# Eight projections by seven block products each, their sums on VectorE, and a new order of the edge scatters

## The edit

Each projection's weights, inputs and outputs are cut into halves: output features (chunks m and m + 4 form a pair), input features, and tokens (192 columns each). Of the 32 pairs of the eight layers, 31 are computed as seven products of four matmuls with 192 columns each (Winograd's form of Strassen's scheme) in place of 16 matmuls with 384 columns; pair 0 keeps `chunk_T`. The sums of the inputs (four of 128 x 768, for layers 0, 6 and 7, reused where the input is the same) and of the weights (four of 128 x 512 for each pair, one of them in place in the ring) are made on VectorE, which also evicts five of the eight partial results of a pair; ScalarE evicts three. Softplus works in halves, with the absolute value on ScalarE; `dedup` runs in parts between the pairs. The chunks of a pair stand next to each other in the stream. The loops of VectorE and ScalarE over the layers become straight code. GpSimd writes the edges in groups of eight columns, first the weights of a group to their two tables, then its counts to theirs; the counts of the last two of six groups come after the weight tables have been fetched, and the count tables are fetched later, for use later.

```diff
+            def product(to, w_, x_, start, stop, done):
+                for k in range(KH):
+                    last = pe.matmul(to[:, 0:HN], w_(k), x_(k), start=(start and k == 0), stop=(stop and k == KH - 1),
+                                     skip_group_check=True)
+                last.then_inc(done, 1)
...
+            def product_1(layer, i):
...
+                product(pair_banks_of(i)[0], chunk(2 * i, 0), x_part(layer, 0, 0), True, False, W.products)
+            def product_6(layer, i, ex):
...
+                pe.wait_ge(W.w_summed, 4 * j - 1)
...
+                product(pair_banks_of(i)[1], w_sum(ex, i, 1), x_sum(layer, 1), True, False, W.products)
+            def pair(layer, i, ex, next_layer=None, next_ex=None):
...
+                product(c, chunk(r + 1, 0), x_sum(layer, 0), True, False, W.products)
+                pe.wait_ge(W.put, right_begun(j))
+                product(b, w_sum(ex, i, 0), x_sum(layer, 2), False, False, W.products)
+                pe.wait_ge(W.kept, both_kept(j))
+                product(a, chunk(r, 1), x_part(layer, 1, 0), False, True, W.products)
+                if next_layer is not None:
+                    product_1(next_layer, (i + 1) % 4)
+                pe.wait_ge(W.put, lower_begun(j))
+                pe.wait_ge(W.w_summed, 4 * j)
+                product(c, w_sum(ex, i, 2), x_part(layer, 1, 1), False, True, chunk_used)
+                if next_layer is not None:
+                    product_6(next_layer, (i + 1) % 4, next_ex)
+                pe.wait_ge(W.put, c22_out(j))
+                product(b, chunk(r + 1, 1), x_sum(layer, 3), False, True, chunk_used)
...
-            with pe.Fori(0, 5) as layer:
-                layer_A(layer)
...
+            with pe.Fori(1, 4) as layer:
+                for i in range(4):
+                    pair(layer, i, ex0, layer if i < 3 else layer + 1, ex0)
...
+            def sum_w(j):
...
+                if j > 2:
+                    v.wait_ge(W.products, p7_of(j - 2))
+                    v.wait_ge(W.products, p6_of(j - 2))
+                tt(ex[:, 0], upper[:, 0:512], lower[:, 0:512], ALU.subtract).then_inc(W.w_summed, 1)
+                tt(lower[:, 0:512], lower[:, 0:512], lower[:, 512:1024], ALU.add).then_inc(W.w_summed, 1)
+                v.wait_ge(W.w_summed, 4 * j - 2)
+                tt(ex[:, 1], lower[:, 0:512], upper[:, 0:512], ALU.subtract).then_inc(W.w_summed, 1)
+            def sum_w_last(j):
...
+                tt(ex[:, 2], ring[:, j % 4 * 2, 512:1024], ex[:, 1], ALU.subtract).then_inc(W.w_summed, 1)
...
+            def begin_right(j):
+                to, sc_ = part_of(j, 0, 1)
+                v.wait_ge(W.products, p6_of(j))
+                v.wait_ge(W.kept, first_kept(j))
+                stt(to, pair_banks_of(j)[1][:, 0:HN], sc_, kept_first[:, 0], ALU.mult, ALU.add).then_inc(W.put, 1)
...
+            def softplus(n, part):
...
+                if part == 0:
+                    v.wait_ge(sp_out, 2 * n + 1)
+                    ts(tmp[0], tmp[1], 1.0, None, ALU.add).then_inc(sp_in, 1)
+                    v.wait_ge(sp_in, 3 * n + 1)
+                    v.wait_ge(sp_out, 2 * n + 2)
+                    step(stt(tmp[0], tmp[0], -1.0, tmp[1], ALU.add, ALU.subtract))
...
+            for j in range(1, LASTP + 1):
+                layer, i = divmod(j, 4)
+                begin_lower(j)
+                put_c22(j)
+                if j + 2 <= LASTP:
+                    sum_w(j + 2)
+                if j < 3:
+                    dedup(0, 1, (j - 1,))
+                if 4 < j < 25:
+                    dedup((j - 1) // 4, (j - 1) % 4 // 2, ((j - 1) % 2,))
...
+                put_c12(j)
+                if j < LASTP:
+                    begin_right(j + 1)
+                if j + 2 <= LASTP:
+                    sum_w_last(j + 2)
+                put_c21(j)
+                if 1 <= layer < 5 and i:
+                    softplus(layer - 1, i - 1)
...
+                if layer > 5:
+                    divide_values(j - 24)
...
-            for n in range(ET // 2):
-                if n % GT_ == 0:
-                    pool.wait_ge(spots_ready, 2 * (n // GT_) + 2)
-                lo, hi = n, ET // 2 + n
-                put(w_lo, kidx, wts, lo, w_lo_put, n)
-                put(w_hi, kidx, wts, hi, w_hi_put, n)
-                put(n_lo, ridx, count, lo, n_lo_put, n, compute_op=ALU.add)
-                put(n_hi, ridx, count, hi, n_hi_put, n, compute_op=ALU.add)
+            for g in range(4):
+                put_weights(g)
+                put_counts(g)
+            put_weights(4)
+            put_weights(5)
+            pool.wait_ge(sp_in, 14)
+            table_in(mask[:], w_lo, w_lo_put)
+            table_in(late_w.rearrange("p (b n) -> p b n", b=NB), w_hi, w_hi_put)
...
+            put_counts(4)
+            put_counts(5)
...
+            pool.wait_ge(W.put, c21_out(LASTP))
+            table_in(CT[:], n_lo, n_lo_put)
+            pool.wait_ge(av_taken, HP)
+            table_in(late_n.rearrange("p (b n) -> p b n", b=NB), n_hi, n_hi_put)
```

More of the change, by code:

```diff
@@ L80 @@
 TP0 = 2 * NB
[L81 to L84, removed]
+T_LN2 = TP0 + 2
 T_LN3 = T_LN2 + 2 * NB
@@ L87 @@
 T_FE = T_Q + 8
+LAYERS = 8
+LASTP = 4 * LAYERS - 1
+HN = N // 2
+KH = KB // 2
 D_W = NB - 1
@@ L136, in __init__, with p1_of, p6_of, p5_of @@
         self.turn = over and sem(tag + "turn")
+class ProductSems:
+    def __init__(self, sem):
+        self.x_summed = sem("x_summed")
+        self.w_summed = sem("w_summed")
+        self.products = sem("products")
+        self.kept = sem("kept")
+        self.put = sem("put")
+def p1_of(j):
+    return 5 * j - 4
+def p6_of(j):
+    return 5 * j - 3
+def p5_of(j):
+    return 5 * j - 2
+def p7_of(j):
+    return 5 * j - 1
+def p2_of(j):
+    return 5 * j
+def right_begun(j):
+    return 1 if isinstance(j, int) and j == 1 else 5 * j - 5
+def lower_begun(j):
+    return 5 * j - 3
+def c22_out(j):
+    return 5 * j - 2
+def c12_out(j):
+    return 5 * j - 1
+def c21_out(j):
+    return 5 * j if isinstance(j, int) and j == LASTP else 5 * j + 1
+def first_kept(j):
+    return 3 * j - 2
+def both_kept(j):
+    return 3 * j - 1
+def c11_out(j):
+    return 3 * j
 class Chain:
@@ L245, in YN, with pair_home, x_of, pair_x_sums @@
             return Y[:, s, :].rearrange("p (b d) -> p b d", b=NB)
+        def pair_home(layer):
+            return (0, 1, 2, 3, 4, 5, 0, 3)[layer]
+        def x_of(layer):
+            return YT(layer - 3) if isinstance(layer, int) and layer > 5 else xnT
+        def pair_x_sums(layer):
+            return x_sums[isinstance(layer, int) and layer == 6]
+        def pair_w_sums(j):
+            return w_sums[j >= 20][:, j % 2]
+        def pair_banks_of(j):
+            return bank[0:3] if j % 2 else bank[3:6]
         landed = [sem(f"landed{r}") for r in range(SLOTS)]
@@ L401, in load @@
                 sp.dma_start(ring[:, r, :], stream[c]).then_inc(landed[r], 16)
-            for r in range(2):
+            for r in range(4):
                 load(r, r)
@@ L407, in _ @@
                 sp.dma_start(table.rearrange("(p m) a -> p (m a)", p=P), blank).then_inc(filled, 16)
-            for r in range(2, SLOTS):
+            for r in range(4, SLOTS):
                 load(r, r)
@@ L578, in _, with put_weights, put_counts @@
             pool.wait_ge(filled, 64)
-            pool.wait_ge(wts_ready, 1)
-            for n in range(ET // 2):
-                if n % GT_ == 0:
-                    pool.wait_ge(spots_ready, 2 * (n // GT_) + 2)
-                lo, hi = n, ET // 2 + n
-                put(w_lo, kidx, wts, lo, w_lo_put, n)
-                put(w_hi, kidx, wts, hi, w_hi_put, n)
-                put(n_lo, ridx, count, lo, n_lo_put, n, compute_op=ALU.add)
-                put(n_hi, ridx, count, hi, n_hi_put, n, compute_op=ALU.add)
+            pool.wait_ge(setup_ready, 2)
+            def put_weights(g):
+                pool.wait_ge(spots_ready, 2 * g + 2)
+                for n in range(GT_ * g, GT_ * g + GT_):
+                    put(w_lo, kidx, wts, n, w_lo_put, n)
+                    put(w_hi, kidx, wts, ET // 2 + n, w_hi_put, n)
+            def put_counts(g):
+                for n in range(GT_ * g, GT_ * g + GT_):
+                    put(n_lo, ridx, count, n, n_lo_put, n, compute_op=ALU.add)
+                    put(n_hi, ridx, count, ET // 2 + n, n_hi_put, n, compute_op=ALU.add)
             def table_in(dst, table, done):
@@ L759, in _, with evict_T @@
[L759 to L766, removed]
-            act.wait_ge(mixs_ready, 8)
[L768 to L774, removed]
+            def evict_T(m, b):
+                act.wait_ge(chunk_used, 1 + m // KH)
+                act.activation(Y[:, 0, m * N:(m + 1) * N], bank[b][:, 0:N], ACT.Identity,
+                               bias=sbias[:, m:m + 1], scale=scale[:, m:m + 1]).then_inc(t_evicted, 1)
@@ new lines, in keep_first @@
+            def keep_first(j):
+                layer, m = divmod(j, 4)
```

(247 more changed lines are left out.)

115 lines of the change are left out of this document (41 added, 74 removed).

## The program it belongs to

```python
# L0 mix                                 # L0 gnn
q, k, v = proj(Wq, bq), proj(Wk, bk), proj(Wv, bv)
q = softplus(q / scale); k = softplus(k / scale)
kv = cumsum(k[..., :, None] * v[..., None, :], axis=2)
...
q = x @ wq.T + bq;  k = x @ wk.T + bk;  v = x @ wv.T + bv
q2 = q @ wiq.T + biq;  k2 = k @ wik.T + bik;  v2 = v @ wiv.T + biv
mask = full((N, N), -inf).at[src, dst].set(softplus(edge_type_weights)[edge_type - 1])
...
attn = softmax(einsum('hnd,hmd->hnm', q2, k2) * scale + mask[None])
# L1 gnn: sums over edges src -> dst, so a pair counts as often as it has edges
h_prime = segment_sum(e[:, None] * h[dst], src, num_segments=N)
```

## Baseline

| | before |
|---|---|
| median of 3 runs | 1027.94 us (1027.44 to 1028.08) |
| span of the profiled execution | 1024.8 us |
| TensorE matmul busy | 1001.6 us (98%) |
| TensorE weight load busy | 539.2 us (53%) |
| VectorE busy | 370.4 us (36%) |
| ScalarE busy | 203.3 us (20%) |
| GpSimd busy | 308.7 us (30%) |
| mean granted TensorE clock | 1.000 |
| chain that ended last | TensorE 89%; `chunk_T`'s matmuls 36% of the span |

### One profiled run, no edit

How to read it: one execution, slowest core, us unless ns; L and a number is a source line. 1 busy time by engine, 2 the same in 40 slices (tenths; PEclk the granted TensorE clock), 3 DMA queues, 4 the chain that set the end, 5 groups by cost and what they waited for, 6 DMA issues and landing times.

```text
span 1024.8 us, 10403 instructions
## 1 busy us (share of the span) xinstructions
PE 1001.6 (98%) x3591; PEld 539.2 (53%) x3591; DVE 370.4 (36%) x1030; ACT 203.3 (20%) x416; POOL 308.7 (30%) x241
## 2 busy tenths in 40 slices
PE   5999999999999999999999999999999999999998
PEld 4555555555555544554456655644444455447433
DVE  6033563046300045840226111045203048667514
ACT  3123221111111115850012121121101110101320
POOL 2788887878888850000000000020000000000000
PEclk9999999999999999999999999999999999999999
DMA  9756546454544471003136989881532304729996
GB/s 326 201 86 160 128 103 151 100 136 101 126 102 101 103 236 62 1 21 103 52 118 229 341 318 360 300 312 42 185 102 100 100 21 154 273 91 327 361 365 242
DMA packets 63421, 172.76 MB, mean 169 GB/s; under 512 B 22176, under 2 KB 22912, under 8 KB 63248
## 3 DMA queue, kind: packets, MB, share of 16 engines
q1 hardware_dynamic: 38800, 146.56, 42.5%
q0 software_dynamic: 20528, 14.06, 8.2%
q10 hardware_dynamic: 4048, 11.59, 3.1%
HBM read 160.22 MB, written 11.95 MB: 168 GB/s over the span
## 4 chain that ended last, share of the span: by engine, by line
PE 89%; DVE 3%; issue 3%; DMA 3%; ACT 1%; POOL 0%; ACTq 0%; DVEq 0%; POOLq 0%
PE bank L1058 36%; PE bank L1069 16%; PE bank L1045 9%; PE bank L1306 6%; PE bank L1633 3%; PE bank L1652 3%; PE bank L1521 3%; PE bank L1331 3%; PE bank L1159 2%; PE bank L1476 2%; PE bank L1677 1%; PE bank L1242 1%; PE bank L1145 1%; DMA ys<-Y 1%; DMA k<-in_c 1%
## 5 line engine op out<-in xcount | busy, mean ns | idle before, releaser
L1058 PE MATMUL bank<-xnT,ring 128*128 128x384 f32 x896 | 292.4, 487 | 1.2 <-ACT xnT L719 1.2
L1058 PEld LDWEIGHTS bank<-xnT,ring 128*128 128x128 f32 x896 | 169.6, 190 | 121.7 <-issue 3.6
L611 POOL DMA_INDIRECT Y<-xs,idx x8 | 7.7, 958 | 495.3 <-DMA xs<-Y 245.9
L557 POOL DMA_INDIRECT n_lo<-count,ridx x48 | 83.3, 1735 | 17.0 <-issue 13.7
L557 POOL DMA_INDIRECT n_hi<-count,ridx x48 | 81.5, 1698 | 17.5 <-issue 13.4
L1069 PE MATMUL bank<-ring,Y 128*128 128x512 f32 x192 | 83.9, 595 | 0.0
L1069 PE MATMUL bank<-ring,xnT 128*128 128x512 f32 x192 | 82.7, 592 | 0.0
L1058 PE MATMUL bank<-Y,ring 128*128 x256 | 82.7, 486 | 0.0
L1306 PE MATMUL bank<-ring,Y 128*128 128x352 f32 x256 | 77.4, 460 | 0.0
L743 ACT ACTIVATE Y<-bank,sbias,scale 128x384 f32 (+1 forms) x48 | 32.2, 670 | 202.3 <-PE bank L1058 179.3
L1058 PEld LDWEIGHTS bank<-Y,ring 128*128 128x128 f32 x256 | 48.6, 190 | 33.9
(11 more groups left out here) (358 smaller groups left out, 1099.3 us busy)
## 6 DMA issues: line engine op xcount, KB each, us to landing
ring<-in_stream SPq DMA_DIRECT2D x144, 512.0 KB
ring<-in_up SPq DMA_DIRECT2D x32, 704.0 KB, 5.9
Y<-in_stream SPq DMA_DIRECT2D x16, 512.0 KB, 8.9
G<-in_stream SPq DMA_DIRECT2D x16, 512.0 KB, 6.4
ring<-in_dn SPq DMA_DIRECT2D x7, 1024.0 KB, 6.0
rows<-keys SPq DMA_DIRECT2D x10, 512.0 KB
ys<-Y ACTq DMA_DIRECT2D x9, 512.0 KB, 7.6
xnT<-in_stream SPq DMA_DIRECT2D x6, 512.0 KB, 11.2
```

Source lines behind the costliest of these rows:

```text
L557: pool.indirect_dma_start(table, bass.IndirectOffsetOnAxis(ap=at[:, e:e + 1], axis=0), what[:, e:e + 1], None, **how).then_inc(done, 16)
L1058: last = pe.matmul(bank[to][:, 0:N], ring[:, r, k * P:(k + 1) * P], rhs(k), start=(k == 0), stop=(k == KB - 1))
```

## On the chip

Slower: a run takes 1.5% more time than it did.

The kernel takes 1043.0 us (median of 4 runs, 1040.82 to 1047.74) against 1027.69 us of the kernel before beside it: 1.0148 times as long, 95% interval 1.0124 to 1.0172. The profiled execution's span went from 1024.8 to 1039.0 us. It is slower, although TensorE's matmul time fell from 1001.6 to 970.1 us: TensorE now idles for 43 us in one place.

What follows compares the result with a forecast made beforehand. TensorE was taken as the limit in the eight projections: 40 us saved, less 10 to 16 us of VectorE stall, leaves 24 to 30 us; with a few us more taken off, 1004 us, range 991 to 1020.

Steps and rivals of the forecast that it cites:

- the reordered scatters: GpSimd's edge writes: taking the last 32 count writes out of the mask's way, to have the mask there earlier.
- may cost part of the lead: GpSimd's writes alternating between two tables, not four, each waiting for the one before; a few us more taken off.
- 40 us of TensorE work saved: Projections: a pair's matmuls fall from 10.26 to 8.97 us on TensorE, so 31 pairs save 40 us.
- 10 to 16 us of stall by VectorE: Projections: VectorE's load, program order and wait for the logarithm stall 2 to 4 us a layer, 10 to 16 in all.
- 8.7 us of work for 9.0 us of TensorE: VectorE's load for a pair of layers 1 to 4, against TensorE's time for that pair, before any wait.
- The comparisons: Four VectorE comparisons in a pair of layers 1 to 4, put at 1.7 us of that pair's load.
- The strongest way to a slower time: VectorE's order and product waits hold pairs over 10.3 us, and the mask comes too late: about 1036 us; slower 0.10.

## Looking back

### Why the prediction was wrong

The main cause: the projections became 31.0 us shorter (335.5 to 304.5 us), but the attention mask, made from tables that GpSimd writes, came 14.5 us later (first score read at 396.45 in place of 381.95 us), and TensorE stood 43.3 us before the third score. With 128 of the 160 writes that the mask needs put back in rounds over four tables, and nothing else changed, the wait went and the kernel took 995.5 us, against 1043.0 us of the change and 1027.8 us of the kernel before. In the change the last of these writes ended 16.6 us later than before (376.8 against 360.2 us): they started 20.2 us later, and at 2.06 in place of 1.74 us each the 160 took 52 us longer, while 32 fewer gave back 56 us.

- *That the reordered scatters would bring the mask earlier, and that alternating between two tables "may cost part of the lead", a few us.* This is the step that failed: the mask came not earlier but 14.5 us later, and in place of a few us the wait for it took 43.3 us, more than the products had saved. The prediction saw the mechanism and did not size it. A round of four tables leaves about 6.25 us from one write to the next one to the same table; a round of two leaves 2.5 us for weights (twice 0.96 us and 0.3 us of issue) and 3.7 us for counts (twice 1.55 and 0.3). Up to the mask, the trace after gives as median time from issue to landing 2.5 us for one weight table and 4.4 us for one count table, so 63 of the 160 writes found the one before not landed and waited, 90.3 us in all, where before 7 of 192 had waited 7.4 us. The Trainium skill ("DMA: Bandwidth & Descriptors", "Anatomy of one DMA — SWDGE (gpsimd) path") puts about 2.0 us of fixed cost on a DMA issued by GpSimd, most of it the receipt that the write has landed; the shortest landing seen here, 2.1 us, agrees. Two tables were enough where landings were as short as that: from 359 to 377 us, with TensorE and VectorE idle and a DMA share of 0.02, writes to the weight tables landed in 2.1 us and followed each other every 1.26 us without a wait, where from 46 to 358 us the median landing at one weight table was 2.7 us. Whether the idle engines or the missing weight stream made it short is not shown.
- *Nothing was said of when the writes start.* They start 20.2 us later, because the comparison that gives the first indices stands behind the block sums. With the comparison and the making of the edge weights put back in front of the sums the kernel took 1034.7 us, 8 us less than the change: the last weight write moved by only 5.9 us, as GpSimd then waited 9.5 us for the next group of keys and 8.7 us more for writes to the same table.
- *Nothing was said of how much lead the mask had.* The trace of before has it: with the first score read from 381.95 us on, which takes 1.1 us, the third score could have begun at 383.06 us and was due at 385.36 us, a lead of 2.3 us. So without an earlier mask a TensorE stage shorter by 31 us could save no more than those 2.3 us; this follows from the times, and no run had the block products with the mask at its old time. With every write in the order of the kernel before, and the block products and the late start kept, the first score was read at 396.45 us and the kernel took 1042.9 us, both as in the change.
- *40 us of TensorE work saved.* Nearly right: eight records of 192 columns take 1.30 us, 162.5 ns each and not 160, so a pair takes 9.1 us against 10.26 us, and 31 pairs save 36 us. One wait of 2.2 us for a product of queries and keys on VectorE, and a lower clock behind it that cost nearly as much, leave some 31.
- *10 to 16 us of stall by VectorE.* Too much: besides that one wait of 2.2 us, TensorE lost under 0.3 us in each 50 us from 50 to 200 us. VectorE was busy 39 us in 50, where 8.7 us of work for 9.0 us of TensorE would be 48. The comparisons were taken at 349 ns plus 84 ns of accumulator read; but records overlap, and the row itself said so: 22.6 us for 80 is 0.28 us each. That is 0.6 of the 1.6 us by which a pair's load was put too high. A sum must use busy time by count, not the mean of one.
- *The strongest way to a slower time, 1036 us.* It had two parts, pairs held at over 10.3 us by VectorE and the mask too late. The second alone, larger than thought, made the loss; the first did not happen, as pairs took 9.1 us. The 1036 us themselves were not added up from rows.

### What to carry to other kernels

When a stage on the busiest engine gets shorter, look for the side inputs that the next stage needs and read from the trace of before how long ahead of need each arrives; here a lead of 2.3 us would have capped a saving of 31 us. A chain of small DMAs in which each waits for the one before to the same table ran here near its own issue rate with four tables in rotation (1.73 to 1.75 us a write), which covered the landing, and not with two (2.06 us); putting work in groups by table can undo what leaving out work wins. Sum an engine's load by busy time over count.

### What the runs showed of the hardware

While GpSimd added two SBUF operands, VectorE's instructions with two SBUF operands stretched. VectorE's part of the mask in the kernel after (start, duration), where GpSimd adds from 379.6 to 391.2 us:

```profile
385.65 3.38 DVE L2150 SCALAR_TENSOR_TENSOR mask<-G 128x1152 f32<-128x1152 f32 x1
389.06 2.31 DVE L2153 SCALAR_TENSOR_TENSOR G<-mask,k 128x128 f32<-128x128 f32 x1
...
392.13 0.29 DVE L2153 SCALAR_TENSOR_TENSOR G<-mask,k 128x128 f32<-128x128 f32 x1
```

The same two operations took 1.36 and 0.29 us before, and the second takes 0.29 us again as soon as GpSimd is done. One run shows the mask without the additions: with 32 more count writes put behind the fetch of the weight tables, the additions ended at 318.4 us and the mask began at 326.17 us, and its first three operations took 1.36, 1.36 and 0.29 us, where in the kernel after they took 1.68, 3.38 and 2.31 us. That is 4.4 us on the path of the mask. GpSimd lost too: the two additions beside VectorE took 3.45 us each, the others 2.35 us. The Trainium skill ("SBUF — State Buffer", "SBUF: two separate sides") says that VectorE with two SBUF inputs and a GpSimd operation that reads SBUF share a pair of ports that one of them holds for a whole instruction while the other is blocked. The rows agree in kind: both engines were slowed where their operations met, and the mask was not in the run where the additions had ended before it.

After 43 us without matmuls the granted TensorE clock was lower: the mean from 390 to 395 and from 395 to 400 us was 0.50, 1.2 of 2.4 GHz, and 1.00 again from 405 to 410 us. The two groups of matmuls behind the gap took 1.65 and 6.61 us, for 0.92 and 5.42 us in the kernel before: 1.9 us more. After a gap of only 2.2 us at 241.6 us the mean from 245 to 250 us was 0.70, and two products that otherwise take 1.46 us took 2.69 and 1.96 us.
